# Three products of zeros behind queries' and keys' projection, and causal masks of all maxima as products of TensorE

## The chip, the cores and the metric

The kernel runs as one program on the 8 cores of one Trainium2 chip; each core has its own sequence of 512 rows and nothing is exchanged. The metric is the device time of the slowest core, in us. Each core has five engines with queues of their own, worked off in order: TensorE (PE; loads of its weights are listed as PEld), VectorE (DVE), ScalarE (ACT), GpSimd (POOL) and SyncE (SP). They wait for one another through semaphores. TensorE's results land in eight banks of PSUM.

## The reference, cut to what matters

Four layers, each an attention and a feed-forward part, each part followed by a layer norm over 128 channels:

```python
x = _layernorm(x + _L0_attn_ref(...)); x = _layernorm(x + _L0_ffn_ref(...))   # 16 heads, not causal
x = _layernorm(x + _L1_attn_ref(...)); x = _layernorm(x + _L1_ffn_ref(...))   # 16 heads, causal, ALiBi
x = _layernorm(x + _L2_attn_ref(...)); x = _layernorm(x + _L2_ffn_ref(...))   # one head, causal, rotary
x = _layernorm(x + _L3_attn_ref(...)); x = _layernorm(x + _L3_ffn_ref(...))   # 16 heads, causal, rotary
...
# a causal attention, as in the fourth layer
att = jnp.einsum('bhqd,bhkd->bhqk', q, k) * scale
att = jnp.where(causal[None, None], att, -jnp.inf)
att = jax.nn.softmax(att, axis=-1)
out = jnp.einsum('bhqk,bhkd->bhqd', att, v)
```

A core has 512 positions, four tiles of 128. In the 16-head attentions a head has 8 channels, in the one-head attention 128.

## The kernel before, in words

The parts of the layers follow each other as phases: `attention_phase` for the first, second and fourth attention, `attention2_phase` for the third, and a phase for each feed-forward part. Each phase writes an order for every engine by hand; nothing is planned at run time. A phase begins when the one before has written the normalised rows, so a phase's end moves all that follows.

**The attention of 16 heads.** Heads come in pairs, eight pairs a phase. Each score is computed twice. First with queries on the partitions, to find the maximum of each row: TensorE writes a bank of scores (L328, `max_fill`), VectorE reduces it (L658) and, after a pair's last bank, puts the negated maxima into the queries' extra channels (L670). These queries are transposed again (L268), copied out by ScalarE (L501), and the scores are computed a second time with keys on the partitions and the maximum already subtracted (L351, `exp_fill`). ScalarE takes their exponential (L507), GpSimd clears what lies above the diagonal (L553) where TensorE has not masked it (L354), and TensorE multiplies with the values (L369, `times_v`). Four heads are turned back (L269) and divided by their sums on VectorE (L638, L640).

In a causal phase a pair fills six banks of maxima. Four hold one head's tile of 512 or 384 keys; the fifth holds both heads' tile of 256 keys, 512 columns in all, and the sixth both heads' tile of 128 keys, 256 columns. The fills use three banks in turn, so a fill waits until VectorE has reduced the third one before it. TensorE's queue goes slot by slot: one fill of maxima, sometimes a set of values' projections or transposes, one fill for the exponentials ten slots behind, sometimes a product with the values.

The causal mask of the first four banks is a second product into the bank (L331): the identity as weights, a 128 x 128 tile of 0 and -1e30 as data, added to the 128 columns at the diagonal. In the fifth and sixth bank VectorE adds the mask instead (L654), to both heads' diagonal tiles in one instruction of 256 columns, followed by a drain and the reduction.

**The attention of one head.** TensorE turns the rows (L1904), multiplies them with five weights (L1910 for queries, queries' rotary partners, keys and keys' partners, each 512 columns; L1914 for values), and then, so that it does not stand, with zeros eight times (`keep_clock_up`, L73; results unused). VectorE rotates queries and keys (L1974, L1975); GpSimd adds the queries' two halves (L1964), VectorE the keys' (L1979). The scores of four tiles follow (L1921), each with its mask product (L1923); maxima on VectorE (L1982), exponentials on ScalarE (L1955), transposes (L1929), and products with the values (L1935), which ScalarE has copied out by then (L1947).

Of the kernel before, what the change touches and what calls it, by code (L numbers as in the profile page):

```python
# [8 lines left out]
ALU = mybir.AluOpType  # L9
# [5 lines left out]
P = 128  # L15
NT = S // P
# [53 lines left out]
def keep_clock_up(nc, bank, const, times):  # L70

    for _ in range(times):
        nc.tensor.matmul(bank, const["zeros"][:, 0:P], const["zeros"][:, :], start=True, stop=True)  # L73


def attention_phase(nc, semaphores, name, x_sb, cats, params, const, causal, alibi, pre_norm, residual, prefetch,
# [8 lines left out]
    with ctx:  # L85
        def sb(label, shape, dt=FP32):
            return ctx.enter_context(nc.sbuf_tensor(f"{name}_{label}", shape, dt))
# [16 lines left out]
        def fills_of(pair):  # L104
            a, b = (HG // 2 * (pair % 2) + i for i in range(2))
            if not causal:
                return ([[(t, j, 0)] for j in (a, b) for t in range(NT)],
                        [[(kt, j, 0)] for kt in range(NT) for j in (a, b)])
            return ([[(3, a, 0)], [(2, a, 0)], [(3, b, 0)], [(2, b, 0)], [(1, a, 0), (1, b, 2 * P)],
                     [(0, a, 0), (0, b, P)]],  # L110
                    [[(0, a, 0)], [(0, b, 0)], [(1, a, 0)], [(1, b, 0)], [(2, a, 0), (2, b, 2 * P)],
                     [(3, a, 0), (3, b, P)]])

        PAIRS = 2 * NG
        MAX, EXP = ([(pair, blocks) for pair in range(PAIRS) for blocks in fills_of(pair)[i]] for i in range(2))
# [50 lines left out]
        mean_var = sb("mean_var", [P, NT, 2])  # L166
        var_eps = sb("var_eps", [P, NT])
        rstd = sb("rstd", [P, NT])
        mask_f = const["mask_f"][:, :]
        ident, head_mask, ident_b, mask_qk, neg_half, ones_row = (  # L170
            const[k] for k in ("ident", "head_mask", "ident_b", "mask_qk", "neg_half", "ones_row"))

# [56 lines left out]
            return causal and alibi and EXP[n][0] < 2  # L229

        FIRST_OF_HEAD_1 = min(n for n in range(NU) if any(j == 1 for _, j, _ in MAX[n][1]))

        def masked_on_dve(n):

            return causal and len(MAX[n][1]) > 1

        CLEARED = [n for n in range(NF) if causal and not masked_on_pe(n)]

# [22 lines left out]
        def _(pe):  # L261
# [37 lines left out]
            def idle(bank, cols):  # L299

                nc.tensor.matmul(bank[:, 0:cols], const["zeros"][:, 0:P], const["zeros"][:, 0:cols], start=True, stop=True)  # L301

            def max_fill(n):
                pair, blocks = MAX[n]
                g = pair // 2
                if n == 0:
                    pe.wait_ge(projection_read, 1)
                    pe.wait_ge(first_qT_ready, 1)
                    pe.wait_ge(masked_by_act, 1)
                elif n % (2 * NU) == 0:  # L310
                    pe.wait_ge(qT_ready, g + 0)
                    pe.wait_ge(rows_copied[g - 1], 16 * HG)
                if n == FIRST_OF_HEAD_1:
                    pe.wait_ge(masked_by_act, 2)
                if n == NU:
                    pe.wait_ge(masked_by_act, 4)
                if n >= len(S1):
                    pe.wait_ge(max_done, n - len(S1) + 1)
                bank = banks[:, S1[n % 3], :]
                if n < LAG:  # L320
                    idle(bank, 384)

                t, first, _ = blocks[0]
                together = len({tile for tile, _, _ in blocks}) == 1
                for t, j, heads, at in [(t, first, len(blocks), 0)] if together else [(t, j, 1, at) for t, j, at in blocks]:
                    on_pe = causal and not masked_on_dve(n)
                    out = bank[:, at:at + heads * k_len[t]].rearrange("p (j k) -> p j k", j=heads)
                    m = nc.tensor.matmul(out, qT[g][:, t * P:(t + 1) * P], k_maskT[g][:, j:j + heads, 0:k_len[t]],  # L328
                                         start=True, stop=not on_pe)
                    if on_pe:  # L330
                        m = nc.tensor.matmul(out[:, :, t * P:k_len[t]], ident_b[:, :],  # L331
                                             mask_qk[:, :].unsqueeze(1).to_broadcast([P, heads, P]), start=False, stop=True)
                m.then_inc(s1_psum, 1)
# [76 lines left out]
            for slot in range(LAG + back_at[-1] + 1):  # L410
# [6 lines left out]
                pair, at = slot // NU - 1, slot % NU  # L417
# [3 lines left out]
                n = slot - LAG  # L421
# [138 lines left out]
        def _(dve):  # L560
            V = nc.vector
# [84 lines left out]
            for n in range(NF):  # L646
                pair, blocks = MAX[n]
                bank = banks[:, S1[n % 3], :]
                dve.wait_ge(s1_psum, n + 1)
                if masked_on_dve(n):  # L650
                    diagonals = [(at + t * P) // P for t, _, at in blocks]
                    both_masked = bank.rearrange("p (b k) -> p b k", b=NT)[
                        :, diagonals[0]:diagonals[1] + 1:diagonals[1] - diagonals[0], :]
                    V.tensor_tensor(both_masked, both_masked, mask_f.unsqueeze(1).to_broadcast([P, 2, P]), ALU.add)  # L654
                    dve.drain()
                t = blocks[0][0]
                if len({tile for tile, _, _ in blocks}) == 1:
                    m = V.tensor_reduce(maxima[pair % 2][:, t, blocks[0][1] % 2:blocks[-1][1] % 2 + 1],  # L658
                                        bank[:, 0:len(blocks) * k_len[t]].rearrange("p (j k) -> p j k", j=len(blocks)),
                                        AX.X, ALU.max)  # L660
                else:
                    for t, j, at in blocks:
                        m = V.tensor_reduce(maxima[pair % 2][:, t, j % 2:j % 2 + 1], bank[:, at:at + k_len[t]], AX.X, ALU.max)
                m.then_inc(max_done, 1)
                if n % NU == NU - 1:
                    heads_here = slice(2 * pair, 2 * pair + 2)
                    dve.drain()
                    if pair % 2:
                        dve.wait_ge(qs_psum, pair)
                    V.tensor_copy(q_cat[:, :, heads_here, SHIFT].bitcast(F32R), maxima[pair % 2][:, :, :]).then_inc(shift_ready, 1)  # L670
                for done in range(NG):
                    if n == back_slot[done] + 1:
                        heads_out(done)
# [1174 lines left out]
def attention2_phase(nc, semaphores, x_sb, const, small, prefetch):  # L1848
# [5 lines left out]
    with ctx:  # L1854
# [25 lines left out]
        x_bank, v_bank, idle_bank = pT_bank[3], pT_bank[1], pT_bank[0]  # L1880
# [21 lines left out]
        def _(pe):  # L1902
# [6 lines left out]
            for n, done in enumerate((None, q_psum, None, k_psum)):  # L1909
                m = nc.tensor.matmul(s_bank[n][:, :], w[:, n, :], xT[:, :], start=True, stop=True)  # L1910
                if done:
                    m.then_inc(done, 1)
            for t in range(NT):
                m = nc.tensor.matmul(v_bank[:, t * D:(t + 1) * D], xT[:, t * P:(t + 1) * P], w[:, 4, :], start=True, stop=True)  # L1914
            m.then_inc(v_psum, 1)
            keep_clock_up(nc, idle_bank[:, :], const, 8)

            pe.wait_ge(q_ready, 1)
            pe.wait_ge(k_ready, 1)
# [282 lines left out]
```

## Time and profile before

| what | us |
|---|---|
| timed runs, slowest core | 485.84 and 490.95 (median 488.4) |
| the profiled execution, slowest core | 485.41 |
| its span, from the first to the last instruction | 483.5 (core 2; the other cores 478.0 to 482.2) |
| TensorE busy in the span | 430.5 (89%) |
| VectorE busy | 304.8 (63%) |
| ScalarE busy | 266.0 (55%) |
| GpSimd busy | 163.7 (34%) |

Busy time is an average over phases with different limits. The ends of matmuls are modelled: a product is listed as busy until its results are out, while the next one already runs, so TensorE's pace is better read from the start of one product to the start of the next. In a row of a timeline the first number is the start, the second the duration, and the bracket at the end says how long the engine stood before it and what released it. The second attention's maxima run from about 185 to 230 us of the span, the third attention from 289 to 309, the fourth's maxima from about 345 to 390.

### The profile page before, as it was taken

How to read it: one execution, taken by the hardware profiler on the slowest of the kernel's cores; microseconds unless marked ns; L12 is line 12 of the kernel's file. 1: busy time of each engine (PE TensorE's matmuls, PEld its weight loads, DVE VectorE, ACT ScalarE, POOL GpSimd, SP SyncE). 2: the span in 40 equal slices, each digit the busy share in tenths (PEclk: the TensorE clock that was granted, in tenths of full speed). 3: DMA queues.
4: the chain of work that ended last, by engine and by line, in shares of the span. 5: the costliest groups of instructions: out<-in, count | busy, mean ns of one | idle time of the engine just before them, and what ended most of it. 6: DMA issues, size and time to landing. Idle time of an engine off the chain costs nothing. (4 is left out here: it accounts for less than half of the span.)

```text
span 483.5 us, 8725 instructions; the slowest of 8 cores (478.0 to 483.5 us)
## 1 busy us (share of the span) xinstructions
PE 430.5 (89%) x2253; PEld 274.5 (57%) x2267; DVE 304.8 (63%) x669; ACT 266.0 (55%) x499; POOL 163.7 (34%) x209
## 2 busy tenths in 40 slices
PE   7899999896999888899889989897889988879992
PEld 2664553463676646766447745554666645546771
DVE  6587871559699847778154225575768725646665
ACT  1477676286676606766547333372466662835670
POOL 4300002159599302033325101362323341745400
PEclk9999999999799989999999999999989999989997
DMA  7439800000000007530000002000839000000000
GB/s 221 138 73 235 285 31 1 1 1 2 0 1 0 3 28 243 147 149 2 2 1 1 1 1 81 1 1 0 261 88 328 1 3 1 1 0 2 1 1 22
DMA packets 17207, 28.54 MB, mean 59 GB/s; under 512 B 2660, under 2 KB 14448, under 8 KB 16520
## 3 DMA queue, kind: packets, MB, share of 16 engines
q1 hardware_dynamic: 16724, 27.26, 17.9%
q10 hardware_dynamic: 436, 0.73, 0.6%
q8 instruction: 21, 0.34, 0.3%
q14 instruction: 26, 0.21, 0.2%
HBM read 15.92 MB, written 0.26 MB: 33 GB/s over the span
## 5 line engine op out<-in xcount | busy, mean ns | idle before, releaser
L658 DVE TENSOR_REDUCE a_maxima<-a_banks 128x1 f32<-128x512 f32 (+1 forms) x160 | 95.2, 632 | 18.6 <-PE a_banks L328 9.7
L507 ACT ACTIVATE a_probs<-a_banks 128x512 f32<-128x512 f32 (+2 forms) x160 | 82.0, 561 | 33.8 <-PE a_banks L351 31.2
L328 PE MATMUL a_banks<-a_k_maskT,a_qT 128*128 128x512 f32 (+1 forms) x160 | 69.5, 440 | 1.0 <-DVE a_maxima L658 0.2
L351 PE MATMUL a_banks<-a_q_shiftT,a_k_maskT 128*128 128x512 f32 (+1 forms) x192 | 65.9, 381 | 3.5 <-ACT a_q_shiftT L501 3.3
L553 POOL TENSOR_SCALAR_AFFINE_SELECT a_probs<-a_probs 128x128 f32<-128x128 f32 (+1 forms) x84 | 27.6, 333 | 69.0 <-ACT a_probs L507 67.9
L328 PEld LDWEIGHTS a_banks<-a_k_maskT,a_qT 128*128 128x128 f32 x160 | 30.8, 192 | 25.4 <-issue 24.1
L351 PEld LDWEIGHTS a_banks<-a_q_shiftT,a_k_maskT 128*128 128x128 f32 x192 | 34.7, 192 | 8.2 <-issue 6.6
L369 PE MATMUL a_banks<-a_probs,v_heads 128*32 128x512 f32 (+3 forms) x384 | 39.0, 496 | 0.0
L73 PE MATMUL a_banks<-zeros 128*128 128x512 bf16 x132 | 34.1, 400 | 1.4 <-PEq L2125 1.0
L1647 DVE TENSOR_TENSOR m_hid_lo<-m_hid_bank,m_hid_hi 128x512 fp32r<-128x512 f32 x32 | 21.6, 687 | 18.4 <-ACT m_hid_hi L1540 11.8
L1065 POOL TENSOR_TENSOR m_up<-m_gate,m_up 128x512 f32<-128x512 f32 x21 | 29.6, 1414 | 7.8 <-ACT m_gate L1045 7.7
L1057 POOL TENSOR_TENSOR m_w_lo<-weights,m_w_hi 128x384 fp32r<-128x384 f32 x20 | 25.8, 1296 | 9.9 <-ACT m_w_hi L992 9.9
L1559 ACT ACTIVATE m_hid_bank<-m_hid_bank,m_b_sb 128x512 f32<-128x512 f32 x32 | 21.1, 663 | 14.3 <-PE m_hid_bank L750 14.2
L748 PE MATMUL m_out_bank<-m_hid_hi,m_w_hi 128*128 128x512 f32 x59 | 24.7, 419 | 2.8 <-DVE m_hid_lo L1098 1.8
L1015 ACT ACTIVATE m_hid_hi<-m_up 128x512 fp32r<-128x512 f32 x22 | 13.9, 631 | 19.2 <-PE m_out_bank L750 14.5
L749 PE MATMUL m_out_bank<-m_hid_lo,m_w_hi 128*128 128x512 f32 x59 | 23.8, 404 | 0.0
L750 PE MATMUL m_out_bank<-m_hid_hi,m_w_lo 128*128 128x512 f32 x59 | 23.8, 403 | 0.0
L1098 DVE TENSOR_TENSOR m_hid_lo<-m_up,m_hid_hi 128x512 fp32r<-128x512 f32 x22 | 22.5, 1033 | 0.9 <-ACT m_hid_hi L1015 0.9
L73 PEld LDWEIGHTS a_banks<-zeros 128*128 128x128 bf16 x137 | 13.5, 102 | 16.1 <-issue 5.5
L1590 POOL TENSOR_TENSOR m_w_lo<-weights,m_w_hi 128x512 fp32r<-128x512 f32 x15 | 20.0, 1338 | 7.5 <-ACT m_w_hi L1533 5.8
L638 DVE RECIPROCAL a_r_sum<-a_banks 128x16 f32<-128x16 f32 x12 | 3.0, 253 | 28.5 <-PE a_banks L269 28.5
L301 PE MATMUL a_banks<-zeros 128*128 128x384 bf16 (+1 forms) x64 | 19.6, 307 | 0.6 <-DVE a_maxima L658 0.4
(361 smaller groups left out, 945.9 us busy)
## 6 DMA issues: line engine op xcount, KB each, us to landing
a_k_maskT<-zeros SPq DMA_DIRECT2D x9, 1024.0 KB, 8.0
weights<-in_m_w SPq DMA_DIRECT2D x1, 4224.0 KB, 16.9
weights<-in_m_w SPq DMA_DIRECT2D x2, 2048.0 KB, 13.7
a_k_maskT<-a_kT SPq DMA_DIRECT2D x36, 64.0 KB, 2.0
weights<-in_f_h SPq DMA_DIRECT2D x2, 1024.0 KB, 8.6
weights<-in_m_w SPq DMA_DIRECT2D x1, 960.0 KB, 5.8
a_tables<-in_rope ACTq DMA_DIRECT2D x1, 512.0 KB
a_tables<-in_rope SPq DMA_DIRECT2D x1, 512.0 KB, 3.8
```

The source lines that it names most:

```text
L73: nc.tensor.matmul(bank, const["zeros"][:, 0:P], const["zeros"][:, :], start=True, stop=True)
L328: m = nc.tensor.matmul(out, qT[g][:, t * P:(t + 1) * P], k_maskT[g][:, j:j + heads, 0:k_len[t]], start=True, stop=not on_pe)
L351: m = nc.tensor.matmul(bank, k_maskT[g][:, j, kt * P:(kt + 1) * P], q_shiftT[pair % 2][:, S - lens[kt]:S], start=True, stop=not masked_on_ ...
L369: m = nc.tensor.matmul(banks[R * j:R * j + R, ACC, S - lens[kt]:S], v_heads[:, kt, g * HG + j, :], probs[:, n % RING, at:at + lens[kt]], s ...
L507: nc.scalar.activation(probs[:, n % RING, 0:width], banks[:, st_bank[n], 0:width], ACT.Exp, scale=exp_scale).then_inc(exp_done, 1)
L553: nc.gpsimd.affine_select(first, first, pattern=[[0, len(at)], [1, P]], compare_op=ALU.is_ge, fill=0.0, base=0, channel_multiplier=-1).the ...
L658: m = V.tensor_reduce(maxima[pair % 2][:, t, blocks[0][1] % 2:blocks[-1][1] % 2 + 1], bank[:, 0:len(blocks) * k_len[t]].rearrange("p (j k) ...
L748: nc.tensor.matmul(out, wh[at_w], xh[at_x], start=start, stop=False)
L749: nc.tensor.matmul(out, wh[at_w], xl[at_x], start=False, stop=False)
L750: return nc.tensor.matmul(out, wl[at_w], xh[at_x], start=False, stop=stop)
L1057: nc.gpsimd.tensor_tensor(w_parts[1][:, k % WRING, :], raw[:, k, :], w_parts[0][:, k % WRING, :], ALU.subtract).then_inc(w_lo_pool, 1)
L1065: nc.gpsimd.tensor_tensor(up[k % RING][:, :], gate[k % RING][:, :], up[k % RING][:, :], ALU.mult).then_inc(gated_done, 1)
```

## The change

In the 16-head attentions that are causal, the mask of the fifth and sixth bank of each pair becomes a product of TensorE too, of 256 columns for both heads; VectorE's addition and its drain are removed (32 of them in two phases). In the one-head attention three products of zeros are put behind the queries' two products and three behind the keys' two; the eight behind the values become four.

```diff
-        mask_f = const["mask_f"][:, :]
...
-        def masked_on_dve(n):
-
-            return causal and len(MAX[n][1]) > 1
-
...
-                    on_pe = causal and not masked_on_dve(n)
+                    on_pe = causal
                     out = bank[:, at:at + heads * k_len[t]].rearrange("p (j k) -> p j k", j=heads)
                     m = nc.tensor.matmul(out, qT[g][:, t * P:(t + 1) * P], k_maskT[g][:, j:j + heads, 0:k_len[t]],
                                          start=True, stop=not on_pe)
...
-                if masked_on_dve(n):
-                    diagonals = [(at + t * P) // P for t, _, at in blocks]
-                    both_masked = bank.rearrange("p (b k) -> p b k", b=NT)[
-                        :, diagonals[0]:diagonals[1] + 1:diagonals[1] - diagonals[0], :]
-                    V.tensor_tensor(both_masked, both_masked, mask_f.unsqueeze(1).to_broadcast([P, 2, P]), ALU.add)
-                    dve.drain()
...
                 if done:
                     m.then_inc(done, 1)
+                    keep_clock_up(nc, idle_bank[:, :], const, 3)
             for t in range(NT):
                 m = nc.tensor.matmul(v_bank[:, t * D:(t + 1) * D], xT[:, t * P:(t + 1) * P], w[:, 4, :], start=True, stop=True)
             m.then_inc(v_psum, 1)
-            keep_clock_up(nc, idle_bank[:, :], const, 8)
+            keep_clock_up(nc, idle_bank[:, :], const, 4)
```

## Rows read from the trace of the kernel before

**Rows 1.** Span and mean granted clock of the slowest core, from the view by core.

```profile
core 2: 483.5 us, clock 0.974
```

**Rows 2.** Windows: length, busy us (instructions) of PE, PEld, DVE, ACT, POOL; clock; DMA.

```profile
195.90:229.60 33.70, 33.09 (x242) 23.12 (x243) 26.76 (x58) 23.19 (x47) 8.50 (x27) 1.00 0.29 101
355.40:389.30 33.90, 33.13 (x226) 22.68 (x226) 26.84 (x59) 23.18 (x47) 12.40 (x39) 0.95 0.42 140
290.00:298.00 8.00, 7.81 (x32) 3.96 (x30) 3.27 (x5) 1.20 (x2) 1.27 (x1) 1.00 0.36 125
```

**Rows 3.** Waits from 195.9 to 229.6 us: total, times, longest.

```profile
DVE a_banks L654 <- PE a_banks L328: 4.1, 5, 1.3
...
PE a_banks L351 <- ACT a_q_shiftT L501: 1.3, 1, 1.3
```

**Rows 4.** Groups by line and shape, whole span: count, busy us, mean ns, idle before.

```profile
L654 DVE TENSOR_TENSOR a_banks<-a_banks,mask_f 128x256 f32<-128x256 f32 x32 | 13.7, 428 | 8.8 <-PE a_banks L328 8.7
...
L331 PEld LDWEIGHTS a_banks<-mask_qk_sb,ident_b_sb 128*128 128x128 f32 x64 | 12.5, 196 | 0.5
```

**Rows 5.** Timeline of TensorE in the second attention's maxima.

```profile
200.35 0.33 PE L328 MATMUL a_banks<-a_k_maskT,a_qT 128*128 128x256 f32 x1
200.52 0.39 PE L351 MATMUL a_banks<-a_q_shiftT,a_k_maskT 128*128 128x512 f32 x1
...
206.09 0.28 PE L328 MATMUL a_banks<-a_k_maskT,a_qT 128*128 128x256 f32 x1
206.21 0.40 PE L351 MATMUL a_banks<-a_q_shiftT,a_k_maskT 128*128 128x512 f32 x1
...
206.68 0.22 PE L331 MATMUL a_banks<-mask_qk_sb,ident_b_sb 128*128 128x128 f32 x1
206.74 0.39 PE L351 MATMUL a_banks<-a_q_shiftT,a_k_maskT 128*128 128x384 f32 x1
...
211.59 0.39 PE L328 MATMUL a_banks<-a_k_maskT,a_qT 128*128 128x256 f32 x1
211.82 0.39 PE L351 MATMUL a_banks<-a_q_shiftT,a_k_maskT 128*128 128x512 f32 x1
```

**Rows 6.** The same timeline: first and last of eight waits before L328.

```profile
201.38 0.22 PE L354 MATMUL a_banks<-ident_b_sb,mask_qk_sb 128*128 128x128 f32 x1
201.67 0.41 PE L328 MATMUL a_banks<-a_k_maskT,a_qT 128*128 128x384 f32 x1
...
383.41 0.39 PE L351 MATMUL a_banks<-a_q_shiftT,a_k_maskT 128*128 128x384 f32 x1
383.94 0.47 PE L328 MATMUL a_banks<-a_k_maskT,a_qT 128*128 128x512 f32 x1
```

**Rows 7.** Timelines of VectorE and TensorE at the end of the second attention's maxima.

```profile
227.41 0.43 DVE L654 TENSOR_TENSOR a_banks<-a_banks,mask_f 128x256 f32<-128x256 f32 x1 [0.92 <-PE a_banks L328]
227.92 0.69 DVE L658 TENSOR_REDUCE a_maxima<-a_banks 128x2 f32<-128x512 f32 x1
...
229.59 0.27 PE L301 MATMUL a_banks<-zeros 128*128 128x256 bf16 x1 [0.18 <-DVE a_maxima L658]
...
230.56 0.51 PE L268 MATMUL a_banks<-ident_r,q_cat 128*128 128x128 f32 x4 [0.53 <-DVE a_qk_tmp L640]
```

**Rows 8.** Timeline of all engines in the front of the third attention.

```profile
294.76 0.69 DVE L1974 TENSOR_TENSOR a_turned<-a_s_bank,a_tables_sb 128x512 f32<-128x512 f32 x1 [0.43 <-PE a_s_bank L1910]
...
295.38 1.89 PE L73 MATMUL a_pT_bank<-zeros 128*128 128x512 bf16 x8
...
295.64 0.60 ACT L1947 ACTIVATE a_v<-a_pT_bank 128x512 f32<-128x512 f32 x1 [4.80 <-PE a_pT_bank L1914]
296.12 0.69 DVE L1979 TENSOR_TENSOR a_kT<-a_turned,a_partner 128x512 f32<-128x512 f32 x1
...
297.10 1.02 PE L1921 MATMUL a_s_bank<-a_kT,a_qT 128*128 128x512 f32 x2
...
300.23 1.80 PE L1929 MATMUL a_pT_bank<-ident_sb,a_probs 128*128 128x128 f32 x10 [0.41 <-ACT a_probs L1955]
```

## The prediction

> **What bounds the kernel now.** The span of the slowest core is read first: core 2, 483.5 us [rows 1]. The change touches three stages only, so each is read by its own windows: the maxima of the second and of the fourth attention, and the front of the third. In both stretches of the maxima TensorE is busy for about 33 of 34 us, VectorE for 27 [rows 2]. Since the ends of matmuls are modelled, that alone proves no bound; the waits do. VectorE stands for 4.1 us in five waits for the very fills (L328) that it masks at L654 [rows 3]: it has nothing to do while TensorE is at other work (products with the values, transposes). TensorE seldom stands: read from start to next start, its products follow each other without a hole, a 256-column one by 0.12 to 0.23 us, a 128-column mask by 0.06 [rows 5]. Real holes that VectorE causes are few: one or two in each second pair of heads, where the third fill of a pair needs the last bank of the pair before [rows 6], and one at the end of the maxima, where the last queries' transposes wait for VectorE's chain add, reduce, add, reduce, cast, division [rows 7]. So in these stretches TensorE sets the pace, with VectorE close behind and waiting in turn.
>
> **The masks: what goes.** 32 additions of 428 ns [rows 4] leave VectorE, 16 in each of two attentions; with the drain behind each it is 0.51 us from an addition's start to that of its reduction (227.41 to 227.92) [rows 7]. Only what TensorE waited for comes back. There are eight waits at L328, four in each stretch: the first from 201.38 to 201.67, of which a mask's own 0.06 is no wait, so 0.23; the last from 383.41 to 383.94, 0.53 against 0.23 for the slowest single product of [rows 5], so 0.30 [rows 6]. The eight together are 2.3 us. VectorE will finish the last bank of a pair about 1 us earlier there, so I take them as gone. At the end of the maxima TensorE stands 0.18 us for the last maximum and 0.53 for the division [rows 7]; the fourth attention repeats it with 0.72 in all. VectorE's chain is about 1.0 us shorter there and later by one product's time, so these 1.4 us go too; next in line is TensorE itself.
>
> **The masks: what comes.** 32 products of 256 columns go into TensorE's in-order queue, one behind fill five and one behind fill six of each pair. Behind each stand the next scores for ScalarE's exponentials, the transposes and the products with the values, and all move by its price. No row shows a 256-column mask. Below it is bounded by the 128-column mask, 0.06 us from 206.68 to 206.74; above by a 256-column product whose neighbour's weights bind it, 0.23 us from 211.59 to 211.82. Nearest are the same width between wider products, 0.12 (206.09 to 206.21) and 0.17 (200.35 to 200.52) [rows 5]; I take 0.14. Three masks of each attention come before the exponentials start, where TensorE then waits 1.3 us for ScalarE's shifted queries [rows 3]: they are hidden there, apart from one that also stands ahead of the last values' projection in the second attention (0.1 us; 0 to 0.3). The other 13 of each stretch count: 26 x 0.14 = 3.6 us (1.6 to 6.0). The fill's semaphore now comes a mask later, but VectorE starts with the reduction, so it is ahead by 0.4 us a bank. GpSimd, the DMA queues and ScalarE's instructions are the same as before.
>
> The rows have the weights of a mask loading behind the product before it: 196 ns each [rows 4], and yet the mask moves its successor by 0.06. The Trainium skill (TensorE: Matmul & The Clock Gate, The mechanism) says that a weight load overlaps a running product only where the row group differs; ours is the same full array, so by it each mask would pay its load as well. The rows speak against it, and the rival below bounds what it would be.
>
> **The zeros.** Before, eight products of zeros run from 295.38 to 297.10, 0.215 us each, and the scores start then [rows 8]. After, three stand between queries and keys: the keys' products come 3 x 0.215 = 0.65 us later. VectorE already waits 0.43 us for them at 294.76; it waits 1.08, and its rotated keys end at 297.46 in place of 296.81. Three more behind the keys put the values 1.29 us later; ScalarE copies them at 295.64 and the next engine to need them is TensorE at 300.23, so 2.7 us remain and this costs nothing. Zeros end at 295.38 + 1.29 + 4 x 0.215 = 297.53, about when the keys arrive. Scores start 0.4 to 0.65 us later; everything behind them (maxima, exponentials, output) is one chain, so I take +0.55. The granted clock there is 1.00, its upper level of 2.4 GHz [rows 2], so the zeros have none to win back in this execution. Bounds: 0 if something unseen held the scores to 297.6 anyway, 0.65 above.
>
> **Sum.** 3.6 + 0.1 - 2.3 - 1.4 + 0.55 = +0.6 us. On the profiled execution's 485.4 us that is 486.0. The two timed runs are 0.4 and 5.5 us above the profiled one, their median 3.0; since one of the two sits almost on it, I place the new median 1.5 above: **487.5 us**. With the ends of each term (masks 1.6 to 6.0, waits returned fully or not at all, zeros 0 to 0.65) the sum runs from -2.1 to +7.0.
>
> **Rival 1, VectorE sets the pace (faster).** If TensorE's closeness is a shadow of waiting banks, each addition gone shortens the stretch by its full 0.51 us: 26 x 0.51 = 13.3 us, masks free beside it, so 487.5 - 0.05 - 13.3 = about 474 us. For it: VectorE is busy 27 of 34 us, and without its waits a pair's work on it is nearly as long as TensorE's. Against it: the 4.1 us in which it stands idle for exactly these fills. Half of it would be about 481. Chance 0.11, a third of it beyond 2%.
>
> **Rival 2, the weight loads are bare (slower).** It sits at the two new masks of each pair: load 0.196 and the 0.12 of a 256-column product make 0.32 us each, 26 x 0.32 = 8.3 in place of 3.6: 492.2 us. The change costs time as soon as a mask takes over 0.12 us (what the waits return, less the zeros, through 26), and 2% only from about 0.48 us, more than any row of that width. For it: where 128-column products stand behind each other the loads do bind. Against: rows 5. Chance 0.13.
>
> **Rival 3, the clock.** The mean granted clock is 0.95 in the fourth attention's stretch and 1.00 in the second's [rows 2]; 0.05 of 33.9 us against a loss of half is 3.4 us at the lower level of 1.2 GHz, which begins behind the wait for the shifted queries. A mask in that wait makes it shorter; if the clock then holds, up to 1.7 us come back: about 486. Chance 0.08, and as much again that it falls in more places, about 489 (inside the forecast's spread).
>
> **How the numbers follow.** Forecast (TensorE paces, masks cheap but not free, zeros on the path) 0.68, rivals 0.11, 0.13 and 0.08. About 2%, or 9.8 us, is what a measurement of this kernel can tell from no change; runs before differ by 5 us among themselves. Range 483 to 492: down to the low end of the masks' price and a median as near to the profiled run as the better run was, up to rival 2. Faster by over 2%: 0.04, from rival 1's far third. Slower by over 2%: 0.04, for masks of 0.48 us or clock falls in both stretches. Within: 0.92.
>
> **What would show it.** After the change no addition on VectorE between the reductions, and its idle time before the reductions of fills five and six larger, with TensorE as releaser. On TensorE, the step from a mask of 256 columns to its successor: 0.11 to 0.17 right, 0.32 rival 2. The stretches of maxima 33 to 35 us: near 27 is rival 1. The two waits at the end of the maxima gone; if they stay, VectorE's chain was set by something else. In the third attention VectorE's wait for the keys' products near 1.08 us and the scores' start later by about 0.55 us, counted from the queries' first product; if it is not later, the zeros were hidden. The prediction is wrong if the median leaves 483 to 492, and its reasons are wrong if the masks' stretch shrinks by several us while TensorE shows holes.

## The result

The changed kernel takes 479.45 us (median of 11 runs, 479.04 to 481.09) against 485.37 us of the kernel before (median of 10 runs beside them): a ratio of 0.9895, 95% interval 0.9877 to 0.9914. That is 5 to 6 us, within 2%, but outside the predicted range, and faster, where the sum of the forecast gave 0.6 us slower. In most runs of the later comparisons some of the eight cores, two neighbours at a time, ran at a granted clock of 0.81 from the third attention on, and some did not; stages are compared on cores whose clock was not so reduced.

The slowest core of the changed kernel's profile is core 7, with 477.7 us and a granted clock of 0.978 (answers to [rows 1]).

A stage ends with VectorE's last write of x. The timelines of VectorE give those ends: start, length, line (only the last write of each stage is shown; what lies between is left out). First core 0 of the kernel before, then core 2 of the changed one, two cores on which the first attention and the first mixture happened to take the same time.

```profile
171.49 0.72 DVE L829 TENSOR_SCALAR x_sb<-m_u_bank,m_mean_var,m_rstd 128x128 f32<-128x128 f32 x2
...
241.89 1.11 DVE L686 TENSOR_SCALAR x_sb<-a_qk_rot,a_mean_var,a_rstd 128x128 f32<-128x128 f32 x4 [1.27 <-POOL a_rstd L557]
...
284.21 0.40 DVE L829 TENSOR_SCALAR x_sb<-f_gu_bank,f_mean_var,f_rstd 128x128 f32<-128x128 f32 x1
303.22 1.12 DVE L1997 TENSOR_SCALAR x_sb<-a_y,a_mean_var,a_rstd 128x128 f32<-128x128 f32 x4 [1.27 <-POOL a_rstd L1966]
...
331.32 0.40 DVE L829 TENSOR_SCALAR x_sb<-m_c_bank,m_mean_var,m_rstd 128x128 f32<-128x128 f32 x1
400.53 1.12 DVE L686 TENSOR_SCALAR x_sb<-a_qk_rot,a_mean_var,a_rstd 128x128 f32<-128x128 f32 x4 [1.27 <-POOL a_rstd L557]
475.70 1.36 DVE L829 TENSOR_SCALAR x_sb<-m_hid_bank,m_mean_var,m_rstd 128x128 f32<-128x128 f32 x4 [1.26 <-POOL m_rstd L1593]
```

```profile
171.56 0.72 DVE L818 TENSOR_SCALAR x_sb<-m_u_bank,m_mean_var,m_rstd 128x128 f32<-128x128 f32 x2
...
241.01 1.11 DVE L675 TENSOR_SCALAR x_sb<-a_qk_rot,a_mean_var,a_rstd 128x128 f32<-128x128 f32 x4 [1.27 <-POOL a_rstd L552]
...
283.67 0.40 DVE L818 TENSOR_SCALAR x_sb<-f_gu_bank,f_mean_var,f_rstd 128x128 f32<-128x128 f32 x1
303.26 1.12 DVE L1987 TENSOR_SCALAR x_sb<-a_y,a_mean_var,a_rstd 128x128 f32<-128x128 f32 x4 [1.27 <-POOL a_rstd L1956]
...
331.36 0.40 DVE L818 TENSOR_SCALAR x_sb<-m_c_bank,m_mean_var,m_rstd 128x128 f32<-128x128 f32 x1
398.79 1.11 DVE L675 TENSOR_SCALAR x_sb<-a_qk_rot,a_mean_var,a_rstd 128x128 f32<-128x128 f32 x4 [1.27 <-POOL a_rstd L552]
470.83 1.37 DVE L818 TENSOR_SCALAR x_sb<-m_hid_bank,m_mean_var,m_rstd 128x128 f32<-128x128 f32 x4 [1.26 <-POOL m_rstd L1582]
```

From end to end (start plus length), and as means over the eight cores of both profiles, taken the same way:

| stage | core 0 before | core 2 after | mean before | mean after | difference of means |
|---|---|---|---|---|---|
| first attention, first mixture | 172.21 | 172.28 | 173.72 | 173.43 | -0.3 (untouched: chance) |
| second attention | 70.79 | 69.84 | 71.86 | 70.25 | -1.61 |
| filling of the third x (the feed-forward stage) | 41.61 | 41.95 | 41.60 | 41.95 | +0.35 |
| third attention | 19.73 | 20.31 | 19.73 | 20.31 | +0.58 |
| second mixture | 27.38 | 27.38 | 27.39 | 27.38 | 0 |
| fourth attention | 69.93 | 68.14 | 70.21 | 68.16 | -2.06 |
| last mixture | 75.41 | 72.30 | 73.64 | 72.21 | -1.43 |

The means add up to -4.5 us, as the mean spans do (480.5 and 476.1). The time of a run is that of its slowest core, and the slowest stood 3.0 us above the mean before and 1.6 us after; that is the rest of 5.8 us (483.5 to 477.7). Four of the lines were not in the predicted sum, or not at that size: both causal attentions, and the feed-forward stage and the last mixture, in which the change touches no line.

**TensorE in the masks' stretches.** Windows from the first exponentials on; the columns are those of [rows 2]. First core 0 of the kernel before, then core 2 of the changed one:

```profile
195.30:229.80 34.50, 33.36 (x253) 22.01 (x251) 24.60 (x55) 23.29 (x49) 10.13 (x31) 1.00 0.24 88
353.90:388.50 34.60, 33.15 (x248) 21.46 (x248) 25.19 (x57) 23.96 (x50) 12.84 (x39) 1.00 0.35 129
```

```profile
195.00:229.00 34.00, 34.00 (x270) 23.98 (x269) 20.51 (x43) 23.54 (x50) 10.18 (x31) 1.00 0.28 90
354.60:388.60 34.00, 33.78 (x268) 23.29 (x272) 20.37 (x45) 24.50 (x52) 13.81 (x43) 1.00 0.37 128
```

TensorE now has work in 34.00 and 33.78 of 34.00 us: it sets the pace, and VectorE is busy for 20.4 us where it was for 25. The additions are gone, and VectorE's idle time stands ahead of the reductions of the banks that TensorE masks. Of the changed kernel's groups, the reductions of the sixth bank, both heads' tile of 128 keys (answers to the additions in [rows 4]; the 5.0 us are idle time before 16 reductions):

```profile
L647 DVE TENSOR_REDUCE a_maxima<-a_banks 128x2 f32<-128x256 f32 x16 | 6.8, 423 | 5.0 <-PE a_banks L326 5.0
```

**The price of a mask**, in TensorE's timeline of the changed kernel (core 7; answers to [rows 5]):

```profile
205.03 0.28 PE L323 MATMUL a_banks<-a_k_maskT,a_qT 128*128 128x256 f32 x1
205.15 0.28 PE L326 MATMUL a_banks<-mask_qk_sb,ident_b_sb 128*128 128x256 f32 x1
205.26 0.39 PE L346 MATMUL a_banks<-a_q_shiftT,a_k_maskT 128*128 128x512 f32 x1
```

A mask of 256 columns moves its successor by 0.11 us here, 0.12 at most places: 26 x 0.12 = 3.1 us, not far from the 3.6 predicted. So what came back was larger than 3.7 us.

**What came back.** The same place in the first pair of heads of the fourth attention, TensorE alone: core 0 of the kernel before, core 2 of the kernel before (the core of [rows 2, 6]) there and one pair of heads later, core 2 of the changed kernel.

```profile
355.51 0.39 PE L351 MATMUL a_banks<-a_q_shiftT,a_k_maskT 128*128 128x384 f32 x1
356.22 0.41 PE L328 MATMUL a_banks<-a_k_maskT,a_qT 128*128 128x384 f32 x1 [0.32 <-DVE a_maxima L658]
356.47 0.22 PE L331 MATMUL a_banks<-mask_qk_sb,ident_b_sb 128*128 128x128 f32 x1
356.53 0.39 PE L351 MATMUL a_banks<-a_q_shiftT,a_k_maskT 128*128 128x384 f32 x1
357.06 0.47 PE L328 MATMUL a_banks<-a_k_maskT,a_qT 128*128 128x512 f32 x1
357.37 0.22 PE L331 MATMUL a_banks<-mask_qk_sb,ident_b_sb 128*128 128x128 f32 x1
357.46 0.50 PE L268 MATMUL a_banks<-ident_r,q_cat 128*128 128x128 f32 x4
357.81 0.47 PE L351 MATMUL a_banks<-a_q_shiftT,a_k_maskT 128*128 128x256 f32 x2
```

```profile
356.95 0.63 PE L351 MATMUL a_banks<-a_q_shiftT,a_k_maskT 128*128 128x384 f32 x1
357.38 0.52 PE L328 MATMUL a_banks<-a_k_maskT,a_qT 128*128 128x384 f32 x1
...
361.26 0.39 PE L351 MATMUL a_banks<-a_q_shiftT,a_k_maskT 128*128 128x384 f32 x1
361.82 0.41 PE L328 MATMUL a_banks<-a_k_maskT,a_qT 128*128 128x384 f32 x1 [0.17 <-DVE a_maxima L658]
...
362.13 0.39 PE L351 MATMUL a_banks<-a_q_shiftT,a_k_maskT 128*128 128x384 f32 x1
362.66 0.47 PE L328 MATMUL a_banks<-a_k_maskT,a_qT 128*128 128x512 f32 x1
```

```profile
355.58 0.39 PE L346 MATMUL a_banks<-a_q_shiftT,a_k_maskT 128*128 128x384 f32 x1
355.81 0.34 PE L323 MATMUL a_banks<-a_k_maskT,a_qT 128*128 128x384 f32 x1
...
356.27 0.39 PE L323 MATMUL a_banks<-a_k_maskT,a_qT 128*128 128x512 f32 x1
356.50 0.22 PE L326 MATMUL a_banks<-mask_qk_sb,ident_b_sb 128*128 128x128 f32 x1
356.56 0.48 PE L263 MATMUL a_banks<-ident_r,q_cat 128*128 128x128 f32 x4
356.88 0.47 PE L346 MATMUL a_banks<-a_q_shiftT,a_k_maskT 128*128 128x256 f32 x2
```

From the first of these products to the last it is 2.30 us before (355.51 to 357.81) and 1.30 after (355.58 to 356.88): 1.0 us from two waits, one of 0.71 - 0.23 and one of 0.53 - 0.23, and from the products behind each wait, which are slower (0.31 in place of 0.23 from a 512-column fill to its mask, 0.35 in place of 0.32 for the transposes). Only the 0.32 is marked as idle time in the trace; the second wait shows in the starts alone. On core 2, which the prediction read, the clock was at its lower level of 1.2 GHz in the first pair (granted clock 0.50 from 356 to 358 us), so its products are slow (0.43 us a step) and no wait stands out; the two waits come one pair later there, with steps of 0.56 and 0.53 us. By the prediction's reckoning the eight waits of both stretches are 2.4 us on core 0 and 2.3 on core 2: reading the slow core hid hardly any of them.

The end of the maxima in the fourth attention: the last fill, the next exponentials' zeros and the last queries' transposes (answers to [rows 7]), core 0 before and core 2 after:

```profile
381.86 0.36 PE L328 MATMUL a_banks<-a_k_maskT,a_qT 128*128 128x256 f32 x1
...
383.73 0.27 PE L301 MATMUL a_banks<-zeros 128*128 128x256 bf16 x1 [0.18 <-DVE a_maxima L658]
...
384.70 0.51 PE L268 MATMUL a_banks<-ident_r,q_cat 128*128 128x128 f32 x4 [0.53 <-DVE a_qk_tmp L640]
```

```profile
380.92 0.37 PE L323 MATMUL a_banks<-a_k_maskT,a_qT 128*128 128x256 f32 x1
...
382.97 0.50 PE L263 MATMUL a_banks<-ident_r,q_cat 128*128 128x128 f32 x4
```

2.84 us become 2.05: both waits are gone as predicted, and with the mask of 0.12 that is new in between 0.91 us came back per stretch, not 0.71 or 0.72.

**The third attention's front**, changed kernel, core 2 (answers to [rows 8]):

```profile
290.35 0.69 DVE L1964 TENSOR_TENSOR a_turned<-a_s_bank,a_tables_sb 128x512 f32<-128x512 f32 x1 [1.08 <-PE a_s_bank L1899]
...
292.55 1.10 PE L1911 MATMUL a_s_bank<-a_kT,a_qT 128*128 128x512 f32 x2
```

VectorE waits 1.08 us for the keys' products, the value predicted, and the stage is 0.58 us longer (0.55 predicted).

### The profile page after: what moved, and what is told of

Same layout as the page of the kernel before. It is cut to its first block and busy times, and to the rows that moved or that the text cites. A ratio compares the mean times of both kernels' runs of the same rounds, so it can differ in the third digit from the quotient of the medians.

```text
span 477.7 us, 8743 instructions; the slowest of 8 cores (474.6 to 477.7 us)
## 1 busy us (share of the span) xinstructions
PE 429.0 (90%) x2301; PEld 276.3 (58%) x2301; DVE 292.0 (61%) x637; ACT 265.4 (56%) x499; POOL 163.6 (34%) x209
## 5 line engine op out<-in xcount | busy, mean ns | idle before, releaser
L323 PE MATMUL a_banks<-a_k_maskT,a_qT 128*128 128x512 f32 (+1 forms) x160 | 68.4, 432 | 0.0
L73 PE MATMUL a_banks<-zeros 128*128 128x512 bf16 x137 | 33.1, 382 | 0.8 <-PEq L2115 0.6
L326 PE MATMUL a_banks<-mask_qk_sb,ident_b_sb 128*128 128x128 f32 (+1 forms) x96 | 23.2, 242 | 0.0
L1087 DVE TENSOR_TENSOR m_hid_lo<-m_up,m_hid_hi 128x512 fp32r<-128x512 f32 x22 | 21.5, 990 | 0.9 <-ACT m_hid_hi L1004 0.9
```

## Experiments

Stages are end to end times, taken as above. The second attention has two lengths, 1.2 to 1.5 us apart, in every kernel, depending on how the mixture ahead of it ended; where two values stand, the second is the longer one. The longer one came on four cores of the first profile before and on two of the one after.

### The two halves of the change

masks_only has the change without the move of the zeros, zeros_only the move alone:

```
zeros_only:
+                    keep_clock_up(nc, idle_bank[:, :], const, 3)
...
-            keep_clock_up(nc, idle_bank[:, :], const, 8)
+            keep_clock_up(nc, idle_bank[:, :], const, 4)
```

> The masks of the fifth and sixth banks as products of TensorE, the zeros of the one-head attention as before. Theory A (the second attention loses 0.9 us and the fourth 1.8, because TensorE's waits for VectorE were longer than predicted; what else the change won is TensorE's clock falling in fewer places): the phases lose 2.6 us together, the third attention stays at 19.73 us, the whole is 0.6 us faster than the change, about 478.9. Theory B (the zeros win the rest by the clock in later phases): only the 2.6 us, about 482.8. Theory C (the rest is chance of the clock in the profiled executions): 2.6 us like for like, and the times spread over 5 us as the kernel before.

> The three products of zeros twice in the one-head attention, four behind the values; the masks as before. Theory A: the third attention takes 20.3 us in place of 19.73, nothing else moves: 0.6 us slower than before, a ratio of 1.001. Theory B: the later phases (second expert part, fourth attention, last expert part) show fewer stretches at the lower clock, and the whole is 2 to 3 us faster than before.

> The changed kernel once more, for the clock of its eight cores. Theory A: no core falls to the lower clock at the start of the exponentials of the second and fourth attention (0 of 16), where before 4 of 16 did, and the last part's fall is 3.4 us or none. Theory C: a few of 16 fall here as well, and the last part shows falls of 6.8 or 10.2 us too.

> The kernel before once more, for the clock of its eight cores. Theory A: again some of 16 core-stages fall to the lower clock at the start of the exponentials, each costing 1.1 to 1.6 us, and most cores fall for 3.4 to 10 us in the last part. Theory C: falls in other places and numbers, with no pattern that the change could have removed.

| | second attention | feed-forward | third | fourth | ratio to before |
|---|---|---|---|---|---|
| before_again | 70.6, 72.1 | 41.60 | at 0.81 | at 0.81 | |
| masks_only | 69.85, 71.35 | 41.95 | 19.73 | 68.15 | 0.9967 (0.994 to 0.9995) |
| zeros_only | 70.7, 72.1 | 41.60 | 20.30 | 69.92 | 1.0002 (0.9961 to 1.0042) |
| change_again | 69.84, 71.4 | 41.94 | 20.30 | 68.15 | |

The parts add without touching each other. All of the gain in the attentions and the 0.35 us in the feed-forward stage are the masks'; the 0.58 us of the third attention are the zeros'. The zeros win nothing back later (theory B falls): 70.7, 69.92 and a last mixture of 73.8 us are no better than before. change_again repeats the stages of the first profile, without a fall of the clock at the start of the exponentials, as theory A has it. The ratios are nearer to 1 than that of the first comparison because here most cores were at 0.81: at that clock the fourth attention takes 75.75 us with the masks moved and without, so the change gains little there.

### Is it TensorE's pace, and the additions' absence?

masks_twice issues each new 256-column mask twice; masks_and_additions has the masks as products and VectorE's additions as well. In both the mask is added twice, which leaves the maxima as they are.

```
masks_twice (on masks_only):
+                    if on_pe and len(MAX[n][1]) > 1:
+                        m = nc.tensor.matmul(out[:, :, t * P:k_len[t]], ident_b[:, :], ...)
masks_and_additions (on the kernel before):
-                    on_pe = causal and not masked_on_dve(n)
+                    on_pe = causal
```

> The masks as products, each of the new 256-column masks issued twice (the mask is added twice there, the maxima are the same); the zeros as before the change. Theory A (TensorE paces the stretches of the maxima once VectorE's additions are gone, so each mask costs its step of about 0.12 us): 13 more products count in each stretch, so the second attention goes from 69.85 us (masks alone) to about 71.4 and the fourth from 68.15 to about 69.7 on cores whose clock holds; the whole about 3.1 us above the masks alone. Rival (VectorE paces, masks are free beside it): 69.85 and 68.15 stay. Rival (a mask pays its weight load as well, 0.32 us): 74.0 and 72.3.

> The masks as products and VectorE's additions as well (the mask is added by both, the maxima are the same); the zeros as before. It takes the gain of the additions away and leaves the price of the products. Theory A (the gain is TensorE's waits for the banks and for VectorE's last divisions): both waits come back, so the second attention is the kernel before's 70.8 us plus 13 x 0.12 = about 72.3, the fourth 69.9 + 1.6 = about 71.5 on cores whose clock holds; the whole 3 to 4 us slower than before. Rival (the gain comes from the products themselves, as a fuller TensorE or a shorter program, not from the additions' absence): 69.9 and 68.2. For the fill of the third x (41.60 us before, 41.95 with the masks changed): if VectorE's fetch of its instructions moved because 32 additions and 32 drains are gone, it is back at 41.60 here; if the products on TensorE did it, 41.95.

masks_twice: 71.50 us in the second attention (71.4 expected), +1.65 for 13 masks, 0.127 us each; in the fourth no core kept its clock, so there is no such value. The masks cost their step, no weight load (0.32), and are not free; the ratio to the kernel before is 1.0043 (1.0007 to 1.0079). masks_and_additions (ratio 1.0007, 0.998 to 1.0034): 71.6 and 70.65 us (72.3 and 71.5 expected). Beside the additions the products cost only 0.7 to 1.0 us a stage, as part of them falls into TensorE's waits (the step of 0.71 us from 355.51 on is 0.44 there); with the additions taken away it is 69.85 and 68.15, so their absence beside the products is worth 1.8 and 2.5 us. The rival, a gain from the products themselves, falls. masks_and_additions, core 2, ends of the second mixture and the fourth attention (332.61 to 403.25, 70.64 us):

```profile
332.21 0.40 DVE L829 TENSOR_SCALAR x_sb<-m_c_bank,m_mean_var,m_rstd 128x128 f32<-128x128 f32 x1
402.14 1.11 DVE L686 TENSOR_SCALAR x_sb<-a_qk_rot,a_mean_var,a_rstd 128x128 f32<-128x128 f32 x4 [1.27 <-POOL a_rstd L557]
```

### The clock in the wait ahead of the exponentials

In the kernel before the clock fell there on some cores (the second attention on cores 1 and 3, the fourth on 2 and 7). Window on core 1 of the kernel before; the clock stands third from the end:

```profile
195.00:198.40 3.40, 3.40 (x15) 3.21 (x15) 2.28 (x5) 1.48 (x4) 0.00 (x0) 0.50 0.38 96
```

Such a stage takes 72.4 in place of 70.8 us, or 71.0 in place of 69.9. In the table of means these falls are 0.4 of the 1.61 us of the second attention and 0.3 of the 2.06 of the fourth; another 0.35 of the 1.61 comes from the longer length, which two cores fewer had. hole_filled and hole_again are the kernel before with five products of zeros in that wait; masks_and_hole_filled and masks_and_hole_again have the masks moved, the zeros of the third attention as before, and the same five products.

```
+                if n == 0 and causal:
+                    keep_clock_up(nc, banks[:, IDLE_BANK, :], const, 5)
```

> The kernel before, with five products of zeros more in TensorE's wait ahead of the first exponentials of the two causal attentions. Theory A (part of the change's gain is that the clock no longer falls at that place on some of the eight cores, because a mask stands in that wait): no fall there on any core in either attention (before it fell on about 7 of 36 core-stages), 70.8 and 69.9 us on all, and the slowest core 1 to 2 us faster than the kernel before; at worst the zeros cost 0.3 us a stage where they outlast the wait. Rival (the falls are chance and have nothing to do with that wait): falls on about 3 of 16, the same time as before within 0.5 us.

> The kernel before with five products of zeros more in the wait ahead of the first exponentials of both causal attentions. Theory A (falls at that place come from the wait): none on any core whose clock holds otherwise, where the kernel before and the one with the zeros moved showed seven in some 38 core-stages; the mean span of cores whose clock holds 0.3 to 0.7 us below that of the kernel before. Rival (chance): one fall in five again, the same mean span.

> The masks as in the change, the zeros of the third attention as before, and five products of zeros more in TensorE's wait ahead of the first exponentials of the two causal attentions. Theory A: second attention 69.85, fourth 68.15 and third attention 19.73 us on cores whose clock holds, no falls at the start of the exponentials; against the change itself 0.6 us faster, against the kernel before 5 to 6 us. Rival (the zeros' place in the third attention is worth something later, or the added zeros outlast the wait): the same as the change or up to 0.6 us slower.

> The masks as in the change, the zeros of the third attention as before, five products of zeros more in the wait ahead of the first exponentials. If the zeros behind the projection of queries and keys cost what the third attention shows, 0.58 us, this is 0.6 us faster than the change on cores whose clock holds and as much at the lower clock. Rival: the same as the change within 0.2 us, the 0.58 us being won back by something later.

> The changed kernel once more. On cores whose clock holds behind the third attention: second attention 69.85, filling of the third x 41.95, third attention 20.31, fourth 68.15 us, and no fall of the clock at the start of the exponentials. Theory A (beside 2 us that return on every core, the rest of the gain comes from clock falls at the start of the exponentials and in the last mixture, on cores whose clock holds): mean span of such cores about 476.3 us against about 480.2 of the kernel before. Where the clock of a whole die is at its lower level through the fourth attention, that stage takes 75.75 us with and without the change, and the whole differs by 2 to 3 us at most. Rival (the gain of the first comparison was chance between executions): mean spans of such cores within 2 us of each other.

Over all profiles, stages whose wait holds neither a mask nor zeros: 7 falls in 46 (3 of 32 in the second attention, 4 of 14 in the fourth). Stages with a mask or with zeros in it: none in 132. That the wait makes the falls is as good as shown. What it is worth is less sure: hole_filled has a ratio of 0.9979 (0.9939 to 1.002), hole_again 1.0031 (0.9998 to 1.0065), and the mean span of cores with a granted clock over 0.965 in all their runs is 480.2 us (42 cores), as for the kernel before (480.2, 177 cores), where 0.3 to 0.7 us less was expected. By the counts it is about 0.5 us a core.

change_third: 69.85 (71.31 on the one core with the longer length), 41.95, 20.31, 68.15 us, on the eight cores of the profiled run. Over all comparisons the mean span of cores with a clock over 0.965 is 476.2 us for the change (144 cores) and 480.2 for the kernel before: the gain of the first comparison was no chance. masks_and_hole_filled has 69.83, 41.93, 19.73 and 68.02 us and a ratio of 0.9941 (0.9904 to 0.9977), masks_and_hole_again 69.85, 41.95, 19.73 and 68.02 us. Both save the 0.58 us in the third attention, but their mean span is 476.3 (53 cores, standard error 0.26): on the whole kernel the expected 0.6 us was not found, and no version is shown to beat the change.

### The stages that the change does not touch

fourth_only and second_only move the masks in one attention; masks_and_short moves them in both and gives VectorE back, where it waits 5 us for the values' products, as many instructions as it lost, 15 one-element writes and 17 drains an attention.

```
fourth_only: return causal and alibi and len(MAX[n][1]) > 1      (masked_on_dve; the additions stay where it is true)
second_only: return causal and not alibi and len(MAX[n][1]) > 1
masks_and_short (on masks_only), ahead of the last groups' division:
+            if causal:
+                dve.drain()
+                for _ in range(15):
+                    V.memset(r_sum[0:1, 0:1, 0:1], 0.0)
+                    dve.drain()
+                dve.drain()
```

> The masks as products in the fourth attention only, VectorE's additions kept in the second, the zeros as before. Theory A (each stretch pays and returns for itself): second attention 70.8 us (72.1 with the later start), fourth 68.15 on cores whose clock holds. The filling of the third x at 41.60 if it is the 32 instructions missing ahead of it on VectorE that lengthen it, at 41.95 if the code of the later stages counts. Rival (the stretches help each other, through the clock or where VectorE's instructions lie): second below 70.5 or fourth above 68.5.

> The masks as products in both causal attentions, the zeros as before, and in each attention 15 one-element writes and 17 drains on VectorE, where it waits 5 us for the values' products behind its maxima: as many instructions as the 16 additions and 16 drains that left. Theory A (where VectorE's instructions lie in its program decides f1 and the last mixture): filling of the third x back at 41.60, last mixture 73.0 to 73.8 us on cores whose clock holds, second and fourth attention 69.85 and 68.15 as with the masks alone. Rival (what comes ahead of these stages on the other engines decides): 41.95, and 71.7 to 72.5.

> The masks as products in the second attention only, VectorE's additions kept in the fourth, the zeros as before. Theory A: second attention 69.85 (71.35 with the later start), filling of the third x 41.95, fourth attention 69.92; the last mixture 72.9 to 73.8 us if the fourth attention's missing instructions shorten it, 72.2 if it is the second's.

The ratios are 1.001 (0.998 to 1.0041) for fourth_only, 0.9984 (0.9955 to 1.0013) for second_only and 1.0006 (0.9961 to 1.0051) for masks_and_short, all three mostly on cores at 0.81 in the fourth attention, where none tells the theories apart; the stages do. fourth_only: 70.65 and 68.2 us in the two attentions, second_only 69.87 in the second; each stretch pays and returns for itself.

Feed-forward stage: 41.60 in fourth_only, 41.95 in second_only, 41.60 in masks_and_short and in masks_and_additions. So it is the number of VectorE's instructions ahead of it, and no work, that costs the 0.35 us. It sits in one step, VectorE's wait for the last product of that stage. That product ends 35.9 us into the stage with and without the change (at 278.91 and 278.02), but VectorE reads it 0.17 us later before and 0.53 after. Core 0 before, core 2 of the change, core 2 of masks_and_short (start, length, idle time before it):

```profile
279.08 0.75 DVE L1837 SCALAR_TENSOR_TENSOR f_acc<-f_h_bank,f_scales_sb,f_xT 128x512 f32<-128x512 f32 x1 [11.52 <-PE f_h_bank L1748]
```

```profile
278.55 0.75 DVE L1826 SCALAR_TENSOR_TENSOR f_acc<-f_h_bank,f_scales_sb,f_xT 128x512 f32<-128x512 f32 x1 [11.88 <-PE f_h_bank L1737]
```

```profile
279.40 0.75 DVE L1832 SCALAR_TENSOR_TENSOR f_acc<-f_h_bank,f_scales_sb,f_xT 128x512 f32<-128x512 f32 x1 [11.51 <-PE f_h_bank L1743]
```

The Trainium skill (Runtime: NRT & Kernel Launch, Instruction fetch mechanics) says that an engine's instructions are refilled block by block while it runs, mostly hidden. A block's border that comes to lie at this wait would do what is seen; no run here shows the refill itself, and that it is the cause stays argued.

Last mixture: 72.95 to 75.6 us on all 18 cores of kernels in which the fourth attention keeps its additions (the kernel before, zeros_only, masks_and_additions, hole_again), 71.7 to 72.6 on 30 of 32 cores without them (the other two 73.7 and 73.9), fourth_only's 72.2 among them. Core 4 before and after, columns as in [rows 2], clock third from the end:

```profile
402.70:475.70 73.00, 60.76 (x241) 41.38 (x243) 48.17 (x98) 42.34 (x73) 28.06 (x28) 0.95 0.00 1
```

```profile
403.30:475.00 71.70, 59.67 (x241) 40.72 (x243) 47.88 (x99) 42.48 (x73) 28.05 (x28) 0.97 0.00 1
```

The products are the same 241; the changed kernel spends less time at the lower clock. That is not all of it: four cores before and six of the change lose the clock once before the stage's end, 24 to 26 us into it, and take 72.95 to 73.1 and 72.2 to 72.6 us, so some 0.6 us are no clock's. The traces show part of it on VectorE, ahead of one and the same instruction: core 4 before, core 0 of the change, core 0 of masks_and_short.

```profile
431.74 0.69 DVE L1604 TENSOR_TENSOR m_weighted<-m_out_bank,m_c_rows 128x512 f32<-128x512 f32 x1 [0.44 <-issue]
```

```profile
429.71 0.69 DVE L1593 TENSOR_TENSOR m_weighted<-m_out_bank,m_c_rows 128x512 f32<-128x512 f32 x1
```

```profile
440.36 0.69 DVE L1599 TENSOR_TENSOR m_weighted<-m_out_bank,m_c_rows 128x512 f32<-128x512 f32 x1 [0.44 <-issue]
```

"issue" says that VectorE waited for nothing that the profile shows. It stands there for 0.44 to 0.46 us on all eight cores of each kernel with the full number of VectorE's instructions, and for 0.09 on all cores of each kernel with 32 or 64 fewer. In masks_and_short, which has the masks and the full number, the 0.44 us are back. So the number of VectorE's instructions ahead decides here too, for 0.35 us.

In masks_and_short no profiled core kept its clock in that stage, so the length of the stage is missing; its mean span on undisturbed cores, 477.8 (12 cores, standard error 0.6), is 1.5 us above the 476.3 of the masks with zeros in the wait, which fits. second_only left the length open too (478.7, standard error 0.6). fourth_only's mean of 477.0 (12 cores, standard error 0.5) is the kernel before less 1.8 in the fourth attention and 1.4 in the last mixture (480.2 - 3.2).

## Why the prediction was wrong

- **TensorE sets the pace of the maxima: right.** It is busy 34.00 of 34.00 us, and masks_twice pays 0.127 us for each further mask. Rival 1 (VectorE's pace, 26 x 0.51 us) and rival 2 (weight loads bare, 0.32 us a mask) are both excluded. Every mask here speaks against the Trainium skill's rule on weight loads (TensorE: Matmul & The Clock Gate, The mechanism), as [rows 5] did.
- **The masks' price: right.** 0.12 to 0.127 us against 0.14; 3.1 to 3.3 us against 3.6.
- **The zeros: right.** +0.58 us against +0.55, with the wait of 1.08 us as worked out.
- **What goes: the step that failed.** "The eight together are 2.3 us" and "these 1.4 us go too" make 3.7; with prices of 1.56 us a stretch the two attentions gained 0.95 and 1.79 net on the cores compared above, so 2.5 + 3.35, about 5.9 us, came back (0.2 less where the later runs' 70.6 us are taken for the second attention before). The eight waits were there and all went, as predicted, 2.4 us by the starts. The end of the maxima gave 0.91 a stretch for 0.7, as the idle time marked in the trace starts only at the modelled end of the product before. The other 1.7 us are the term that was missing: a wait was priced as the hole in the starts, without the slower products behind it (0.31 to 0.23 us from fill to mask) and without steps elsewhere that were 0.04 to 0.13 us longer and not counted as waits.
- **The clock (rival 3): in part.** A mask in the wait does keep the clock, at 1.1 to 1.6 us a fall against up to 1.7 estimated; but such falls came on 4 of 16 core-stages before, and their whole worth is some 0.5 us of the mean.
- **What was not in the sum at all:** +0.35 us of the feed-forward stage and -1.4 us of the last mixture. VectorE's missing instructions shift what comes after them in its program: the 0.35 us and 0.35 of the 1.4 are shown to hang on their number. The prediction said of the other queues that they stay the same, and took that for the later stages staying the same.
- **The placing of the median: wrong by 1.5 us.** Ten runs of the kernel before have a median of 485.37, the profiled run's 485.41; two runs, of which one was 5 us off, were no ground for 1.5 us.

Still open is why the last mixture keeps its clock longer without the fourth attention's additions, and which other steps shorten it. Part of the 5.9 us between the medians is not the stages' either: in the two profiles the slowest core stood 3.0 us above the mean before and 1.6 after.

## What to carry to other kernels

Read waits over the whole of a stretch: where the clock fell, two of them moved to the next pair of heads. Take the worth of a wait from the starts at both of its ends, from the last product that ran at its usual step to the next one that does, and not from the idle time alone; where one engine only just paces another, moving 0.4 us of work to the pacing engine at 0.12 us can still shorten it. Taking instructions out of an engine's program shifts every later one, and stages without an edit can move by some tenths to over a microsecond.

## What the runs showed of the hardware

- The same work and the same releaser, with 32 instructions fewer ahead on VectorE: 0.53 in place of 0.17 us between the end of a product of TensorE and VectorE's reading of it, and 0.17 again with 32 instructions that do nothing.
- VectorE stands for 0.44 us ahead of an instruction with nothing in the profile to wait for, and which instruction that is depends on how many stand ahead of it: counted in the trace with the engine's waits, the 1212th where all are there (last mixture), the 828th in the changed kernel (second mixture, at no cost to the stage).
- A wait of TensorE costs more than its length: the fill behind it takes 0.31 us to its mask in place of 0.23, at a granted clock of 1.00.
- At a granted clock of 0.81 the fourth attention takes 75.75 us with the masks on either engine, 77.0 with both and 77.73 with masks_twice: there the price of the masks and what comes back cancel. The Trainium skill (TensorE: Matmul & The Clock Gate, Seeing it yourself) tells of a third level of 13/16, 0.8125, to which a whole die is taken. The traces agree with the level and not with the whole die: in change_again cores 6 and 7 are at 0.81 through the fourth attention, and cores 4 and 5 of the same die at 1.00.
